# A mixture-of-experts tail re-spaced: a tile in every slot behind the convolution

## The chip, the cores and the metric

The kernel runs on one core of a Trainium2 chip. The metric is device time in microseconds (us); before the change three runs gave 2500.91, 2502.84 and 2506.38, so the median is 2502.84. Lower is better.

## The reference

The input x is (4, 64, 64, 256) in fp32. Two layers follow each other, and both add to their input:

```python
# 1: deformable 3x3 convolution on the normalised input
off  = conv3x3(x, offset_kernel) + offset_bias          # 27 numbers per pixel
mask = sigmoid(off[..., 18:])
gyx  = base + 1 + patch + off[..., :18]                 # where each tap samples
bil  = einsum('bhwkg,bhwkgc->bhwkc', w, xp[b, ys, xs]) * mask   # 4 corners per tap
x    = x + bil.reshape(..., 9*256) @ kernel + bias
# 2: mixture of 8 experts, the best 2 per token
t    = layernorm(x)
p    = softmax(t @ router_w.T);  rw, re = top_k(p, 2)   # rw scaled to sum 1
y    = sum over the two: rw * (gelu(t @ w1[e] + b1[e]) @ w2[e] + b2[e])
out  = x + t + y
```

## The kernel before, in words

The 16384 pixels are 32 blocks ("supers") of 512 tokens, each of four columns of 128 tokens. Every engine runs one long program that is written out as a loop over slots, 0 to END, and in each slot it does a fixed list of things, if they are due. A slot is an order and no time: engines meet only at semaphores. The first 576 slots (SLOTS) each carry one convolution step, 18 to a block: GpSimd (POOL) issues two indirect gathers of corners into a ring of five slots (L461), ScalarE (ACT) scales the first corner (L561), VectorE (DVE) adds the other three (L888), TensorE (PE) transposes the result one slot later (L1041), ACT copies it (L566), and PE multiplies it by the convolution weights three slots later (L969). POOL may gather for a slot when DVE has finished the slot five before.

The experts' work goes by nine groups of blocks (GROUPS), of which (20,24), (24,28), (28,31) and (31,32) matter here. Group (28,31) is three blocks, group (31,32) is one. For each group DVE routes and sorts the tokens; then POOL *scatters* the rows into a buffer sorted by expert (L479, two DMAs for each column of 128 tokens). The sorted rows are read in *tiles* of 256 rows (L429, on SyncE's queue, three slots ahead of use, three buffers). There are 164 tiles in all. Tile i with slot x does this:

- slot x: PE transposes the rows (L1031, the X_TURN step); an early tile also has its first expert matrix copied by ACT (L596)
- slot x+1: ACT copies the transposes (L583); for a late tile DVE copies the expert matrix instead (L839 reads the expert's number, L840 copies twice 128x512)
- slot x+2: PE multiplies by the first matrix (L1057, "first product")
- slot x+3: ACT applies gelu (L577)
- slot x+4: PE multiplies by the second matrix and adds the bias (L1010, L1013, "second product"), ACT copies the result out (L606), and SyncE writes it to DRAM (L418)

A *result* of one column of tokens ("comb") is then: POOL gathers the two expert rows (L493), into three buffers, ACT prepares the sum (L601), DVE adds the two (L849), SyncE writes the output (L411). In a slot each engine keeps a fixed order. DVE: expert matrix of the tile, result, root (slot 582 for the last block), norm (584), routing of a group, convolution sums. POOL: corner gathers, scatters, results. SyncE: outputs, tile results, tile loads. PE: last block's transposes and routing (L983, L989, L993, L1000, L1001), second product, transposes of a new tile, convolution, first product.

`schedule()` computes all slots from the tables at lines 42 to 48. A tile group starts four slots after its last scatter; its tiles are STEPS slots apart; its results begin COMB_LAGS slots after its last tile and wait on POOL until all of the group's tiles are in DRAM; scatters begin SCATTERS slots after the group's last convolution block.

`bank()` gives each tile its PSUM banks. While the convolution runs, a tile's first and second product share bank 5:

```python
    if i < FIRST_LATE:
        return {4: 4, 5: 5, 6: 5}[n]
    return n if i % 2 == 0 else {4: 2, 5: 3, 6: 0}[n]
```

so that the first product of a tile waits until the result of the tile before is copied out. From tile FIRST_LATE on, tiles alternate between two sets of three banks that the convolution no longer needs, and DVE, not ACT, copies their expert matrix. In the kernel before, FIRST_LATE is 132.

Slots before the change: tiles 120 to 139 (group (24,28)) stand in slots 560 to 602, at first 2.2 apart (129 in 580, 130 in 582, 131 in 584, 132 in 586, 133 in 589); tiles 140 to 155 in 603 to 618; tiles 156 to 163 in 619 to 626. Scatters of (28,31) stand in 586 to 591, of (31,32) in 596 and 597. Results of (20,24) stand in 570 to 589, of (24,28) in 609 to 624, of (28,31) in 625 to 636, of (31,32) in 637 to 640.

## Time and profile before

| | |
|---|---|
| median of three runs | 2502.84 us |
| the profiled execution | 2501.8 us, span of the trace 2500.0 us |
| PE busy | 2301.5 us (92%) |
| PEld busy | 2058.6 us (82%) |
| DVE busy | 1968.1 us (79%) |
| POOL busy | 1691.1 us (68%) |
| ACT busy | 1549.1 us (62%) |
| mean granted TensorE clock | 0.981 of full speed |

The shares are means over stages. Up to about 2250 us the 16 DMA engines are busy nearly without a break, since the convolution's gathers keep them so; after that their share is a half to two thirds. The last matmul is at 2470 us, and the last 30 us are results. The change touches what stands between 2200 and 2470 us. A row of the timeline tells, in brackets, how long the engine had been idle before the instruction, and what ended the idle time.

### The profile page before, as it was taken

The numbers are of one execution on the slowest core, as the hardware profiler recorded it, in microseconds if no ns is written. First come the engines' busy times: TensorE is split into PE (matmuls) and PEld (weight loads), VectorE is DVE, ScalarE is ACT, GpSimd is POOL, SyncE is SP. The second block draws the span as 40 slices with busy tenths as digits, with TensorE's granted clock in tenths as the row PEclk, the third lists the DMA queues.
The fourth block names the chain that finished last, engine by engine and source line by source line (L and its number), as shares of the span: only waits on it lengthen the run. The fifth ranks groups of instructions, "written<-read, shape, count | busy, mean of one in ns | idle before, by whom it ended". The sixth has DMA issues, their size and how long they took to land.

```text
span 2500.0 us, 48980 instructions
## 1 busy us (share of the span) xinstructions
PE 2301.5 (92%) x14358; PEld 2058.6 (82%) x14358; DVE 1968.1 (79%) x5904; ACT 1549.1 (62%) x3744; POOL 1691.1 (68%) x1703
## 2 busy tenths in 40 slices
PE   7799998978999999999999999999999998999795
PEld 6788888856898888889888987888878887888695
DVE  4789999867797789779987889778977988776243
ACT  4565555535666676667666676667666766666374
POOL 1657665776557777777777777777777777765445
PEclk9899999989999999999999999999999999999997
DMA  9999999989999999999999999999999999995465
GB/s 308 358 384 399 402 400 374 343 338 355 371 346 353 380 383 369 355 361 388 380 353 358 389 375 343 352 381 378 365 353 366 386 375 344 354 368 188 159 206 178
DMA packets 367330, 869.88 MB, mean 348 GB/s; under 512 B 49176, under 2 KB 178456, under 8 KB 366496
## 3 DMA queue, kind: packets, MB, share of 16 engines
q0 software_dynamic: 190464, 671.20, 71.8%
q1 hardware_dynamic: 175344, 193.96, 22.7%
q8 instruction: 124, 2.03, 0.3%
q10 hardware_dynamic: 1264, 1.59, 0.2%
q14 instruction: 134, 1.10, 0.1%
HBM read 729.67 MB, written 142.16 MB: 349 GB/s over the span
## 4 chain that ended last, share of the span: by engine, by line
PE 32%; DVE 29%; DMA 16%; POOL 11%; issue 7%; ACT 4%; ACTq 1%; SPq 0%; DVEq 0%; POOLq 0%
DMA arena<-corner_table,plan_st 12%; PE psum L969 12%; DVE arena L888 10%; DVE psum L888 8%; POOL arena L461 8%; PE psum L1057 6%; PE psum L1013 6%; PE psum L1041 3%; POOL usort L479 3%; DMA xin<-usort 2%; DVE acc L849 1%; PE psum L1031 1%; PE psum L1010 1%; PE psum L938 1%; DMA yg<-ysort,pos 1%
## 5 line engine op out<-in xcount | busy, mean ns | idle before, releaser
L461 POOL DMA_INDIRECT arena<-corner_table,plan_st x1152 | 1147.0, 996 | 504.7 <-issue 241.6
L969 PE MATMUL psum<-wc_sb,bt 128*128 128x256 f32 x4608 | 1106.3, 383 | 18.7 <-ACT bt L566 18.7
L969 PEld LDWEIGHTS psum<-wc_sb,bt 128*128 128x128 f32 x4608 | 847.5, 192 | 118.7 <-ACT bt L566 20.7
L888 DVE SCALAR_TENSOR_TENSOR psum<-arena,plan_st,psum 128x256 f32<-128x256 f32 x1788 | 742.2, 482 | 235.0 <-ACT psum L561 231.5
L561 ACT ACTIVATE psum<-arena,plan_st 128x256 f32<-128x256 f32 x894 | 402.3, 475 | 224.8 <-DMA arena<-corner_table,plan_st 177.2
L566 ACT ACTIVATE bt<-psum 128x512 f32<-128x512 f32 x576 | 339.3, 589 | 230.5 <-PE psum L1041 227.9
L1041 PE MATMUL psum<-ident,arena 128*128 128x128 f32 x2304 | 353.1, 276 | 61.8 <-DVE arena L888 45.7
L1041 PEld LDWEIGHTS psum<-ident,arena 128*128 128x128 f32 x2304 | 282.1, 142 | 147.1 <-DVE arena L888 77.6
L888 DVE SCALAR_TENSOR_TENSOR arena<-arena,plan_st,psum 128x256 f32<-128x256 f32 x894 | 386.5, 473 | 0.0
L888 DVE SCALAR_TENSOR_TENSOR arena<-arena,plan_st 128x256 f32<-128x256 f32 x774 | 315.5, 477 | 65.2 <-ACT arena L561 64.2
L493 POOL DMA_INDIRECT yg<-ysort,pos x256 | 248.8, 972 | 137.7 <-issue 74.4
L1013 PE MATMUL psum<-experts,tile_buf 128*128 x1312 | 330.9, 379 | 0.0
L1057 PE MATMUL psum<-tile_buf,wcur 128*128 128x128 f32 x2624 | 321.7, 276 | 9.0 <-issue 6.9
L479 POOL DMA_INDIRECT usort<-arena,pos x256 | 259.0, 1012 | 102.7 <-issue 77.7
L1057 PEld LDWEIGHTS psum<-tile_buf,wcur 128*128 128x128 f32 x2624 | 307.7, 193 | 10.4 <-issue 10.2
L577 ACT ACTIVATE tile_buf<-psum,experts 128x128 f32<-128x128 f32 x656 | 189.0, 379 | 128.9 <-PE psum L1057 128.7
L1013 PEld LDWEIGHTS psum<-experts,tile_buf 128*128 128x128 f32 x1312 | 226.4, 190 | 22.4
L561 ACT ACTIVATE arena<-arena,plan_st 128x256 f32<-128x256 f32 x258 | 123.7, 502 | 138.1 <-DMA arena<-corner_table,plan_st 137.6
L849 DVE SCALAR_TENSOR_TENSOR acc<-yg,tw,acc 128x256 f32<-128x256 f32 x256 | 123.4, 483 | 79.2 <-DMA yg<-ysort,pos 37.8
L596 ACT ACTIVATE wcur<-experts 128x512 f32 x264 | 152.2, 625 | 51.3 <-issue 51.1
L1010 PE MATMUL psum<-biases,picked 128*128 128x256 f32 x328 | 138.3, 422 | 12.1 <-ACT tile_buf L577 12.1
L606 ACT ACTIVATE tile_buf<-psum 128x512 f32<-128x512 f32 x164 | 96.4, 588 | 49.0 <-PE psum L1013 48.7
(112 smaller groups left out, 1942.5 us busy)
## 6 DMA issues: line engine op xcount, KB each, us to landing
xin<-usort SPq DMA_DIRECT2D x164, 256.0 KB
ysort<-tile_buf SPq DMA_DIRECT2D x164, 256.0 KB, 5.4
arena<-in_x SPq DMA_DIRECT2D x64, 512.0 KB, 12.2
corner_table<-arena SPq DMA_DIRECT2D x128, 256.0 KB, 9.8
arena<-corner_table,plan_st POOLq DMA_INDIRECT x1152, 7.1
out<-acc SPq DMA_DIRECT2D x128, 128.0 KB
usort<-xin SPq DMA_DIRECT2D x20, 256.0 KB
usort<-zeros SPq DMA_DIRECT2D x20, 256.0 KB, 7.7
```

The lines of the kernel that those rows point to most:

```text
L461: pool.indirect_dma_start(ring[r], None, tables[s // BLOCKS], bass.IndirectOffsetOnAxis(ap=plan_st[:, v // HU, CORNERS, v % HU:v % HU + 1] ...
L479: pool.indirect_dma_start(usort[SORT_IN[gi]], bass.IndirectOffsetOnAxis(ap=pos[:, gi % NG, col + kk:col + kk + 1], axis=0), u[s % UR][:, t ...
L493: pool.indirect_dma_start(yg[:, n % NYG, kk, :], None, ysort[gi % NG], bass.IndirectOffsetOnAxis(ap=pos[:, gi % NG, col + kk:col + kk + 1] ...
L561: act.activation(dst, ring[r][:, 0:C], ACT.Copy, scale=plan_st[:, v // HU, 0, v % HU:v % HU + 1]).then_inc(first_corner, 1)
L566: act.activation(bt[:, q % 2, :], psum[:, turn_bank(q), :], ACT.Copy).then_inc(bt_done, 1)
L577: act.activation(hid[:, i % 2, n:n + ROWS].rearrange("p (q a) -> p a q", a=2), psum[:, bank(i, 5), n:n + ROWS].rearrange("p (a q) -> p a q ...
L888: dve.scalar_tensor_tensor(out=dst, in0=ring[(2 * slot + t) % RING][:, q * C:(q + 1) * C], scalar=plan_st[:, v // HU, q, v % HU:v % HU + 1 ...
L969: ins = pe.matmul(psum[:, h, t * C:(t + 1) * C], bt[:, q % 2, n:n + P], wc_sb[:, w:w + C], start=False, stop=k9 == TAPS - 1 and k == KC - ...
L1010: pe.matmul(dst, picked[:, i % NW, h, :].to_broadcast([P, P]), biases[:, 0, :], start=True, stop=False, skip_group_check=True)
L1013: ins = pe.matmul(dst, hid[:, i % 2, n:n + P], experts[:, bass.ds(first + W2_AT + k * C, C)], start=False, stop=k == KC - 1, skip_group_ch ...
L1041: ins = pe.transpose(psum[:, turn_bank(q), n:n + P], bil[q % BILS][:, t, k * P:(k + 1) * P], ident[:])
L1057: ins = pe.matmul(psum[:, bank(i, 5), n:n + ROWS].rearrange("p (a q) -> p a q", a=2), wcur[:, i % NW, h, k * C + m * P:k * C + (m + 1) * P ...
```

## The change

Four numbers that set slots are changed, and the tile from which the spare banks are used.

```diff
-COMB_LAGS = (13, 13, 13, 13, 13, 13, 7, 7, 7)
-SCATTERS = (24, 24, 24, 24, 24, 24, 24, 28, 20)
+COMB_LAGS = (13, 13, 13, 13, 13, 8, 7, 7, 7)
+SCATTERS = (24, 24, 24, 24, 24, 24, 24, 25, 20)
...
         for j in range(tiles(g)):
-            x += STEPS[g] if j else 0
+            x += (STEPS[g] if x < SLOTS + LAG + 1 else min(STEPS[g], 1.0)) if j else 0
...
-FIRST_LATE = next(i for i, x in enumerate(TILE_SLOT) if x > SLOTS + LAG + 6)
+FIRST_LATE = next(i for i, x in enumerate(TILE_SLOT) if x > SLOTS + LAG)
```

Tiles up to 129 keep their slots. Tile 130 stands in slot 581, 131 in 582, and so on to 139 in 590; tiles 140 to 155 in 592 to 607, tiles 156 to 163 in 608 to 615. FIRST_LATE becomes 129. Scatters of (28,31) stand in 583 to 588, those of (31,32) stay in 596 and 597. Results of (20,24) stand in 565 to 584, of (24,28) in 597 to 612, of (28,31) in 614 to 625, of (31,32) in 626 to 629.

On PE, behind the first product of tile 129 (the second row of the piece of before). L1031 are the transposes of a tile, L1057 its first product, L1010 and L1013 a second product. Before:

```order
L1031 MATMUL psum<-ident,xin 128x128 x4
L1057 MATMUL psum<-tile_buf,wcur 128x128 x8
L1010 MATMUL psum<-biases,picked 128x256
L1013 ISA
L1013 MATMUL psum<-experts,tile_buf 128x256
L1013 ISA
L1013 MATMUL psum<-experts,tile_buf 128x256
L1010 MATMUL psum<-biases,picked 128x256
```

And now:

```order
L1031 MATMUL psum<-ident,xin 128x128 x4
L1057 MATMUL psum<-tile_buf,wcur 128x128 x8
L1024 TENSOR_LOAD tid
L1024 ISA x2
L1024 TENSOR_LOAD tid
L1024 ISA x2
L1031 MATMUL psum<-ident,xin 128x128 x4
L1057 MATMUL psum<-tile_buf,wcur 128x128 x8
L1010 MATMUL psum<-biases,picked 128x256
```

Before, the second product of tile 129 follows its first directly; now the transposes of tile 132 and the first product of tile 130 stand between them.

On POOL, from slot 583 on in the new order, where yg is a result's gather, usort1 takes the scatters of (28,31) and usort0 those of (31,32):

```order
 L479 DMA usort1<-arena,pos 5120x256 x4
 L493 DMA yg<-ysort2,pos 128x256 x2
-L479 DMA usort1<-arena,pos 5120x256 x8
-L493 DMA yg<-ysort2,pos 128x256 x2
 L479 DMA usort1<-arena,pos 5120x256 x4
 L493 DMA yg<-ysort2,pos 128x256 x2
-L479 DMA usort1<-arena,pos 5120x256 x8
+L479 DMA usort1<-arena,pos 5120x256 x16
 L479 DMA usort0<-arena,pos 5120x256 x8
 L493 DMA yg<-ysort0,pos 128x256 x32
```

Two results of (20,24) are left behind the first scatter, where three were, and sixteen scatters follow the last of them. The eight scatters of (31,32) are still the last thing ahead of the 32 gathers for (24,28).

On POOL, from the corner gathers of slots 557 to 565 (the first row) on, now:

```order
L461 DMA arena<-corner_table,plan_st 128x1024 x18
L493 DMA yg<-ysort,pos 128x256 x2
L461 DMA arena<-corner_table,plan_st 128x1024 x2
L493 DMA yg<-ysort,pos 128x256 x2
L461 DMA arena<-corner_table,plan_st 128x1024 x2
```

Before, the first row has x28 and reaches to slot 570. The first result's gathers, with their wait for tile 119 in DRAM, have moved ahead of the corner gathers of slots 566 to 570.

## Rows read from the trace of the kernel before

**Rows 1.** Stretches (us; busy by engine, granted clock, DMA share, GB/s)

```profile
2207.00:2298.00 91.00, 87.26 (x536) 78.23 (x536) 62.03 (x183) 61.52 (x159) 45.04 (x49) 0.98 0.76 266
...
2208.00:2211.00 3.00, 3.00 (x12) 2.44 (x11) 2.44 (x6) 0.36 (x1) 1.34 (x2) 0.59 1.03 406
...
2298.00:2374.00 76.00, 57.21 (x387) 51.39 (x388) 24.75 (x88) 31.41 (x99) 38.63 (x39) 0.96 0.52 170
2374.00:2462.00 88.00, 88.00 (x632) 82.47 (x631) 36.43 (x79) 62.18 (x187) 39.87 (x42) 1.00 0.68 202
```

**Rows 2.** The chain that ended last (start, length, what)

```profile
2298.96 1.80 PE psum L1057 x16
...
2331.65 3.56 PE psum L1057 x16
...
2339.22 1.80 PE psum L1057 x16
...
2367.89 1.79 PE psum L1057 x16
...
2374.31 1.79 PE psum L1057 x16
...
2461.90 1.78 PE psum L1057 x16
...
2491.23 2.67 DMA yg<-ysort,pos
```

**Rows 3.** PE by line, 2298.5 to 2374 us (busy, mean ns, idle before)

```profile
L1057 PE MATMUL psum<-tile_buf,wcur 128*128 128x128 f32 x192 | 25.2, 288 | 8.6 <-issue 6.9 <-ACT tile_buf L606 1.7
...
L1010 PE MATMUL psum<-biases,picked 128*128 128x256 f32 x22 | 9.4, 426 | 9.9 <-ACT tile_buf L577 9.9
L1031 PE MATMUL psum<-ident,xin 128*128 128x128 f32 x55 | 8.4, 275 | 0.9 <-DMA xin<-usort 0.9
L989 PE MATMUL psum<-rw,ut 128*128 128x8 f32 x16 | 1.9, 251 | 0.0
L983 PE MATMUL psum<-ident,arena 128*128 128x128 f32 x8 | 1.2, 273 | 0.0
```

**Rows 4.** Timeline of DVE: results, expert copies, positions

```profile
2328.99 1.00 DVE L849 SCALAR_TENSOR_TENSOR acc<-yg,tw,acc 128x256 f32<-128x256 f32 x2 [5.28 <-DMA yg<-ysort,pos]
...
2331.12 0.43 DVE L840 COPY wcur<-experts 128x512 f32 x1 [0.45 <-issue]
...
2341.44 0.22 DVE L822 TENSOR_TENSOR scan<-psum,base_ 128x64 f32<-128x64 f32 x1 [0.51 <-PE psum L1001]
...
2342.25 0.17 DVE L826 CAST pos<-posf 128x8 int32<-128x8 f32 x1
```

**Rows 5.** Timeline of POOL: late scatters

```profile
2331.31 1.08 POOL L479 DMA_INDIRECT usort<-arena,pos  x1 [0.31 <-issue]
...
2362.80 0.99 POOL L479 DMA_INDIRECT usort<-arena,pos  x1 [25.07 <-PE psum L1031]
...
2371.76 1.22 POOL L479 DMA_INDIRECT usort<-arena,pos  x1 [0.30 <-issue]
```

**Rows 6.** Timeline of PE at 2208 us: a wait

```profile
2207.79 0.66 PE L1031 MATMUL psum<-ident,xin 128*128 128x128 f32 x4 [3.04 <-DMA xin<-usort]
```

**Rows 7.** Timeline of POOL: last corner gather of slots 565 and 575

```profile
2208.70 0.94 POOL L461 DMA_INDIRECT arena<-corner_table,plan_st  x1 [0.30 <-issue]
...
2255.76 0.94 POOL L461 DMA_INDIRECT arena<-corner_table,plan_st  x1 [0.30 <-issue]
```

**Rows 8.** SyncE's queue: tile 119 goes to DRAM

```profile
2214.93 0.37 SPq L418 DMA_DIRECT2D ysort<-tile_buf  x1
```

**Rows 9.** Its line, 2150 to 2300 us: landing

```profile
DMA to landing us min/median/max: 2.3/5.1/7.8
```

**Rows 10.** DMA issues, 2205 to 2235 us (count, median us to landing)

```profile
arena<-corner_table,plan_st POOLq DMA_INDIRECT x15, 8.7
```

**Rows 11.** Timeline of ACT: first corners of slot 575

```profile
2271.96 0.90 ACT L561 ACTIVATE psum<-arena,plan_st 128x256 f32<-128x256 f32 x2
```

## The prediction, made before the result was known

> **What bounds the kernel now.** I read the stretches first, then the chain of waits, then the lines of PE in the stretch that stands out, and last the timelines of the engines that PE waits for there. In the stretches [rows 1] the reader is to see three stages. From 2207 to 2298 us PE is busy 87.26 of 91 us: the last convolution steps and the tiles between them are bound by PE. From 2374 to 2462 us it is busy all 88 us. Between the two it is busy 57.21 of 76 us, with the DMA engines at 0.52: here the kernel waits for itself. The chain [rows 2] dates the tiles by their first products: tile 129 at 2298.96, tile 141 at 2374.31, tile 162 at 2461.90. The last 21 steps are 87.59 / 21 = 4.17 us a tile, which is PE's own work; the twelve before took 75.35 us, 6.28 a tile.
>
> The lines of PE [rows 3] say what it waits for: 9.9 us for gelu, because in that order a tile's second product follows its first directly; 1.7 us for the copy out of a shared bank; 0.9 us for a tile's rows; and one hole of 6.9 us. That hole belongs to DVE: it stood 5.28 us before a result whose gathers POOL had issued behind scatters, and the expert copy for tile 133 came only after it, ending at 2331.55 [rows 4]; PE went on at 2331.65. The first product after the hole took 3.56 us instead of 1.80 [rows 2].
>
> **What the change gives, step by step.** PE's work between the first products of tiles 129 and 141 is 12 x 4.17 = 50.0 us, and the last block's transposes and routing on top, 1.9 + 1.2 [rows 3] and two short sums, 3.3 in all by their starts. The stretch holds 22 L1010 (two a tile), so 11 second products, one fewer than first products (about -1.9), and 55 L1031 (four a tile), 1.75 transposes more (+0.8, at 0.44 from start to start). That is 52.2 us, against 75.35 measured: 23.2 us are waiting or a slower clock. The named waits are 19.4 [rows 3], the slow product 1.8, and the rest the modelled ends of matmuls.
>
> The new order removes all of these causes. From slot 580 each slot holds the second product of one tile, the transposes of another and the first product of a third, as from 2374 us on, so gelu has 2.2 us of other PE work or more to finish in. From tile 130 on banks are not shared with the tile before. Tile 129 itself cannot come earlier: its first product waits until tile 128's result leaves the shared bank, as now. And the results that stand behind scatters are two instead of three, the last behind eight scatters and not twenty, so it is gathered about when DVE comes to it. So 23.2 us is the gross gain, and I look for what is late next.
>
> *The last block's sort, in slots 595 to 599.* POOL's eight scatters of (31,32) wait for DVE's positions in slot 595; they were far ahead of the results of (24,28) and now stand right before them. From the end of the first product in slot 594: DVE copies an expert matrix (1.6 us, as from the end of L849 at 2329.99 to 2331.55) and computes positions (2341.44 to 2342.42, 1.0) [rows 4]; eight scatters take from 2362.80 to 2372.98, 10.2 us [rows 5]; the second gather of the first result starts 1.3 us later and lands in 2.67 [rows 2]; DVE then does that result and the expert copy of tile 145, 2.6 us by the rows at 2328.99 [rows 4]. With 0.2 for wake-ups that is 19.6 us. PE, meanwhile, has slot 595 (2.2 us, no second product, since slot 591 has no tile), three full slots of 4.17, and 2.4 us of slot 599 until it needs that copy: 17.1 us. PE waits 2.5 us. Behind the blocked result on DVE only expert copies and results queue up, and one more slot's slack swallows them; on SyncE the tile load behind its output waits too, but is due 8 us later. Bounds: nothing, if DVE is ahead, and 5 us, if the gather lands as late as tile results do at the median [rows 9].
>
> *The clock.* After 3.04 us of idle PE the granted clock was 0.59 over three us [rows 6, 1], and the first product at 2331.65 cost 1.8 us more [rows 2]. A wait of 2.5 us is near that; I take 0.8, between 0 and 1.8.
>
> *Results of (20,24) eight slots behind their tiles.* POOL ends the corner gathers of slot 565 at 2209.6 [rows 7] and now waits for tile 119 in DRAM: issued 2214.93 [rows 8], landing 2.3 to 7.8, median 5.1 [rows 9], so at 2220.0. From there it has the corner gathers of ten slots and the gathers of eight results, 36 DMAs at 1.25 us, and ends at 2265.0, where it ended at 2256.7 [rows 7]. A corner gather lands in 8.7 us [rows 10], so the last one at about 2272.5, and ACT takes it at 2271.96 [rows 11]. So it is late by half a us; at the landing's ends 2 us early and 3.3 us late. PE runs one slot of some 4.3 us behind DVE there and covers most of it. I take 1 us, bounds 0 and 3.3.
>
> *Free of charge.* The expert copies of tiles 129 to 131 move from ACT to DVE, which is busy a third of this stretch (24.75 of 76 us) [rows 1]. POOL's 24 scatters of (28,31), 30.7 us at 1.28 each [rows 5], and the two results between them, 5 us, can start once the result of slot 581 is gathered, some 12 us ahead of tile 129's first product: they end near 2323 and land by 2327. The load of tile 140, which waits for them, stands in SyncE's slot 589, where PE is 7.2 tile steps and most of the routing behind tile 129, about 2329: 2 us in hand, and two slots more until PE wants the rows; were both gone, each us later would be a us lost. From the first product of tile 141 the order is what it was, slot by slot, to the end; the tail behind the last tile stays as it is.
>
> What the copies do to POOL is one place to weigh. The scatter that started during an expert copy took 1.08 us where one beside it took 0.99 [rows 5]: 0.1 us. The Trainium skill, SBUF — State Buffer, section on SBUF's two separate sides, says that an fp32 copy on VectorE locks GpSimd out of a shared pair of ports, so that it cannot write descriptors until the copy ends. By that rule each of four copies during the eight scatters would hold POOL up to its 0.43 us, 1.7 us in all, and PE's wait in slot 599 would be 4.2 us; the trace so far bears out a quarter of that at most.
>
> Sum: 23.2 - 2.5 - 0.8 - 1.0 = 18.9 us. The profiled execution took 2501.8 us, 1.0 under the median of the three runs, so 2482.9, and as a median 2484.
>
> **The rivals.**
> A. *Nothing is late next.* The wait in slot 599 and the gathers cost nothing: 2502.8 - 23.2 = 2480. For it: both costs are within 3 us of zero. Against it: POOL's ten us of scatters in one piece right before the results.
> B. *The new order does not overlap.* If a tile from 129 to 140 still costs what the spare-bank tiles cost now, (2367.89 - 2339.22) / 5 = 5.73 us [rows 2], because loads, copies or expert numbers and not the order set the pace, twelve steps take 11 x 5.73 + 4.17 + 3.3 = 70.5 us, 4.9 less than now: 2498. Against it: the same instructions, one tile a slot, ran at 4.17 for 21 tiles with PE busy all the time.
> C. *The gather loop, slower.* Place: POOL, slots 565 to 575. A result's gathers now stand between corner gathers, and DVE adds the result before the sums of its slot, which free the ring. One turn of the five-slot ring is then 2.5 us for two corner gathers, 2.5 for the result's, the landing, and about 4.4 for ACT and DVE: with 8.7 [rows 10] that is 18.1 us or 3.6 a slot, under PE's 4.3. It decides from a landing of 12.1 us on; ten slots at 6.2 us, which a landing of 21.6 would make, cost 19 us and eat the whole gain. At 25 us it would be 6.9 a slot, 26 us, so 7 us net slower: 2510. For it: the DMA engines are full there (share 1.03 at 2208 us [rows 1]). Against it: a landing of more than twice what the trace has.
>
> **How the numbers follow.** Forecast 0.62, A 0.16, B 0.12, C 0.05; 0.05 for mixtures between the forecast and no change. What a measurement of this kernel can tell from no change is 0.2%, 5 us. Forecast and A are faster; B at 4.9 us is on the edge, half and half; C is slower. Faster 0.88, same 0.07, slower 0.05. The forecast's own bounds are 23.2 less 0 and less 10.1 (5 + 1.8 + 3.3), so 2479.6 to 2489.7; the range goes 2 us below for the spread of the runs and on towards B: 2477 to 2496.
>
> **What would show it.** Right: first products 4.2 us apart from tile 130 on, the 9.9 us of waits for gelu and the 6.9 us hole gone, PE's busy share in the 60 us behind the first product of tile 129 above 0.9; one idle time of 2 to 3 us on PE ended by DVE's expert copy, with DVE waiting for a result's gather and POOL's eight scatters just before; convolution sums ending where they did, within 2 us. Wrong: first products 5.7 us apart (B), POOL late and DVE waiting for ACT's first corners between 2225 and 2275 us (C), or a wait at PE's first product of tile 140 for its rows. The prediction falls if the gain is under 12 us or over 25.

## The result and the profile after

The changed kernel took 2492.64 us (median of 5 runs, 2488.63 to 2495.05), the kernel before beside it 2502.84 (2498.97 to 2506.38); the ratio is 0.9966, 95% interval 0.9954 to 0.9979. In a second comparison it was 0.9947 (0.9927 to 0.9966). So the change makes the kernel 8.5 to 13 us faster by these ratios (10.2 and 11.8 by the medians), where 18.9 were forecast. The direction was right and the time lies in the range; the prediction said that it falls if the gain is under 12 us, and by both medians and the first ratio it is.

The profiled execution took 2490.64 us, with a span of 2488.8. Its stretches (stretch, busy time of PE, PEld, DVE, ACT and POOL, granted clock, DMA share, GB/s), to be read against [rows 1]:

```profile
2207.00:2298.00 91.00, 86.16 (x531) 77.00 (x531) 65.19 (x190) 59.65 (x153) 55.12 (x58) 0.98 0.80 281
2298.00:2374.00 76.00, 72.63 (x514) 66.61 (x514) 25.49 (x92) 42.43 (x135) 32.01 (x33) 1.00 0.55 177
2374.00:2450.00 76.00, 73.31 (x515) 68.86 (x516) 34.54 (x76) 50.55 (x153) 37.95 (x39) 0.98 0.70 212
```

PE is busy 72.63 of the 76 us in which it was busy 57.21: the overlap works. PE by line in the changed kernel, 2301 to 2455 us (busy, mean ns, idle time before), against [rows 3]:

```profile
L1057 PE MATMUL psum<-tile_buf,wcur 128*128 128x128 f32 x560 | 69.9, 279 | 3.5 <-issue 2.9 <-ACT tile_buf L606 0.7
...
L1010 PE MATMUL psum<-biases,picked 128*128 128x256 f32 x66 | 27.5, 417 | 0.1
L1031 PE MATMUL psum<-ident,xin 128*128 128x128 f32 x128 | 19.3, 273 | 0.0
L989 PE MATMUL psum<-rw,ut 128*128 128x8 f32 x16 | 2.0, 257 | 0.9 <-ACT ut L611 0.9
L983 PE MATMUL psum<-ident,arena 128*128 128x128 f32 x8 | 1.3, 286 | 1.5 <-ACT ut L611 1.0 <-DVE arena L857 0.5
```

The 9.9 us of waits for gelu (L1010) and the hole of 6.9 us are gone. What is left are a wait of 2.9 us at one first product, and waits at L983 and L989, the last block's routing, that were not there before.

**The ledger.** I cut both traces at the same first products: of tile 119 (POOL has then not yet reached slot 565, where the new order begins), of 129, 141, 144, 145 and 163. The lengths are differences of the starts of L1057 on PE's timeline; "again" is the profile of a second measure of the same kernel.

| stretch, us | before | changed | again | gain (+) or loss, changed / again | forecast |
|---|---|---|---|---|---|
| 119 to 129, end of the convolution | 95.99 | 99.47 | 97.43 | -3.5 / -1.4 | -1.0 |
| 129 to 141, spare banks | 75.35 | 55.26 | 56.06 | +20.1 / +19.3 | +23.2 |
| 141 to 144 | 12.57 | 12.57 | 12.58 | 0 | 0 |
| 144 to 145, wait for the sort | 4.20 | 7.23 | 7.29 | -3.0 / -3.1 | -2.5 |
| 145 to 163, with the half clock | 74.70 | 76.53 | 75.06 | -1.8 / -0.4 | -0.8 |
| 163 to the end | 34.39 | 35.58 | 35.44 | -1.2 / -1.1 | 0 |
| sum | 297.20 | 286.64 | 283.86 | +10.6 / +13.3 | +18.9 |

Three rows miss: the spare banks gave 3 to 4 us less, the end of the convolution cost up to 2.5 more, the end of the kernel about 1. Their places in the changed kernel, on PE's timeline (start, length, instruction, idle time before it and what ended that):

```profile
2310.75 0.66 PE L983 MATMUL psum<-ident,arena 128*128 128x128 f32 x4 [0.46 <-DVE arena L857]
...
2320.83 0.66 PE L983 MATMUL psum<-ident,arena 128*128 128x128 f32 x4 [0.99 <-ACT ut L611]
...
2330.96 1.95 PE L989 MATMUL psum<-rw,ut 128*128 128x8 f32 x16 [0.94 <-ACT ut L611]
...
2369.46 1.95 PE L1057 MATMUL psum<-tile_buf,wcur 128*128 128x128 f32 x16
...
2376.69 3.50 PE L1057 MATMUL psum<-tile_buf,wcur 128*128 128x128 f32 x16 [2.87 <-issue]
```

The first three rows are the last block's routing, two turns of transposes (L983) and the product with the router (L989): three waits of half a us to one us, 2.4 in all, the first for DVE's norm (L857), the other two for ACT's copy of the transposes (`ut`, L611). The last two rows are tiles 144 and 145 and the sort. Its whole chain stands in the changed kernel's rows of DVE and POOL:

```profile
2359.26 0.17 DVE L826 CAST pos<-posf 128x8 int32<-128x8 f32 x1
...
2374.18 1.00 DVE L849 SCALAR_TENSOR_TENSOR acc<-yg,tw,acc 128x256 f32<-128x256 f32 x2 [9.11 <-DMA yg<-ysort,pos]
2375.42 0.43 DVE L840 COPY wcur<-experts 128x512 f32 x1 [0.24 <-issue]
```

```profile
2359.71 0.98 POOL L479 DMA_INDIRECT usort<-arena,pos  x1 [34.30 <-DVE pos L826]
...
2368.77 0.97 POOL L479 DMA_INDIRECT usort<-arena,pos  x1 [0.30 <-issue]
2370.05 0.99 POOL L493 DMA_INDIRECT yg<-ysort,pos  x1 [0.30 <-issue]
2371.34 0.96 POOL L493 DMA_INDIRECT yg<-ysort,pos  x1 [0.30 <-issue]
```

DVE gives the positions at 2359.43, POOL then issues eight scatters in one piece and only after them the two gathers of the next result; DVE stands 9.11 us before that result, and the expert copy that PE needs comes after it.

### The profile page after: what moved, and what is told of

Same layout as the page of the kernel before. It is cut to its first block, busy times and chain, and to the rows that moved or that the text cites. A ratio compares the mean times of both kernels' runs of the same rounds, so it can differ in the third digit from the quotient of the medians.

```text
span 2488.8 us, 48996 instructions
## 1 busy us (share of the span) xinstructions
PE 2300.8 (92%) x14358; PEld 2060.1 (83%) x14358; DVE 1969.1 (79%) x5910; ACT 1546.0 (62%) x3738; POOL 1692.1 (68%) x1703
## 4 chain that ended last, share of the span: by engine, by line
PE 30%; DVE 29%; DMA 19%; POOL 10%; issue 7%; ACT 4%; ACTq 1%; SPq 1%; DVEq 0%; POOLq 0%
DMA arena<-corner_table,plan_st 14%; PE psum L969 11%; DVE arena L888 10%; DVE psum L888 8%; POOL arena L461 7%; PE psum L1057 6%; PE psum L1013 6%; PE psum L1041 3%; DMA xin<-usort 3%; POOL usort L479 2%; DVE acc L849 2%; PE psum L1031 1%; DVE stats L628 1%; ACT psum L561 1%; PE psum L1010 1%
## 5 line engine op out<-in xcount | busy, mean ns | idle before, releaser
L566 ACT ACTIVATE bt<-psum 128x512 f32<-128x512 f32 x576 | 339.4, 589 | 239.5 <-PE psum L1041 234.7
L1041 PE MATMUL psum<-ident,arena 128*128 128x128 f32 x2304 | 352.7, 276 | 69.6 <-DVE arena L888 51.9
L1041 PEld LDWEIGHTS psum<-ident,arena 128*128 128x128 f32 x2304 | 282.2, 142 | 153.7 <-DVE arena L888 79.7
L1013 PE MATMUL psum<-experts,tile_buf 128*128 x1312 | 331.1, 380 | 0.0
L1057 PE MATMUL psum<-tile_buf,wcur 128*128 128x128 f32 x2624 | 323.1, 277 | 3.9 <-issue 2.9
L1057 PEld LDWEIGHTS psum<-tile_buf,wcur 128*128 128x128 f32 x2624 | 309.3, 193 | 4.7 <-issue 4.5
L1013 PEld LDWEIGHTS psum<-experts,tile_buf 128*128 128x128 f32 x1312 | 226.6, 191 | 22.5
L849 DVE SCALAR_TENSOR_TENSOR acc<-yg,tw,acc 128x256 f32<-128x256 f32 x256 | 123.5, 483 | 75.1 <-DMA yg<-ysort,pos 38.3
L1010 PE MATMUL psum<-biases,picked 128*128 128x256 f32 x328 | 138.3, 422 | 2.2 <-ACT tile_buf L577 2.0
L1031 PE MATMUL psum<-ident,xin 128*128 128x128 f32 x656 | 100.5, 276 | 20.3 <-DMA xin<-usort 18.5
```

Source lines behind the costliest of these rows:

```text
L566: act.activation(bt[:, q % 2, :], psum[:, turn_bank(q), :], ACT.Copy).then_inc(bt_done, 1)
L849: dve.scalar_tensor_tensor(out=acc[:, n % NACC, :], in0=yg[:, n % NYG, kk, :], scalar=tw[:, gi % NG, t, kk:kk + 1], in1=acc[:, n % NACC, : ...
L1013: ins = pe.matmul(dst, hid[:, i % 2, n:n + P], experts[:, bass.ds(first + W2_AT + k * C, C)], start=False, stop=k == KC - 1, skip_group_ch ...
L1041: ins = pe.transpose(psum[:, turn_bank(q), n:n + P], bil[q % BILS][:, t, k * P:(k + 1) * P], ident[:])
L1057: ins = pe.matmul(psum[:, bank(i, 5), n:n + ROWS].rearrange("p (a q) -> p a q", a=2), wcur[:, i % NW, h, k * C + m * P:k * C + (m + 1) * P ...
```

## Experiments

All stretches are cut as in the ledger. The spread of a kernel's runs is 4 to 18 us, so an edit worth 3 us is read from the stretches of one profile each, and the times say whether the whole agrees. Medians were taken on several chips, each beside the kernel before on the same chip; across chips the ratios compare.

| kernel | median us | ratio to before (95% interval) | 119-129 | 129-163 | 163-end |
|---|---|---|---|---|---|
| before | 2502.8 to 2505.2 | 1 | 95.99 | 166.82 | 34.39 |
| changed, first measure | 2492.64 | 0.9966 (0.9954-0.9979) | 99.47 | 151.59 | 35.58 |
| changed, again | 2491.40 | 0.9947 (0.9927-0.9966) | 97.43 | 150.99 | 35.44 |
| routing copies first | 2484.78 | 0.9919 (0.9899-0.9939) | 97.59 | 147.49 | 35.40 |
| scatters spread | 2484.65 | 0.9915 (0.9893-0.9937) | 98.61 | 147.08 | 35.44 |
| results from slot 567 | 2489.78 | 0.9925 (0.9902-0.9948) | 96.93 | 151.04 | 33.50 |
| copies and spread | 2482.48 | 0.9910 (0.9892-0.9928) | 99.51 | 145.24 | 35.41 |
| all three | 2478.72 | 0.9910 (0.9893-0.9927) | 95.81 | 145.04 | 33.86 |
| all three, again | 2480.68 | 0.9910 (0.9894-0.9925) | 98.25 | 145.32 | 33.58 |
| results earlier alone | 2494.38 | 0.9973 (0.9960-0.9985) | 102.09 | 158.23 | 35.51 |
| spacing and banks alone | 2497.97 | 0.9974 (0.9961-0.9988) | 94.10 | 164.63 | 34.25 |
| scatters earlier alone | 2512.86 | 1.0036 (1.0023-1.0048) | 96.85 | 177.55 | 34.68 |
| results and spacing | 2495.31 | 0.9965 (0.9953-0.9978) | 97.28 | 161.97 | 35.59 |
| scatters and spacing | 2495.86 | 0.9971 (0.9958-0.9984) | 95.92 | 161.35 | 34.60 |

**The changed kernel again**, as the measure beside the next three.

> The changed kernel as it is, as the measure for the runs beside it. Both theories expect 2489 to 2495 us, and the same places late: the first product of tile 129 some 2.8 us later than in the kernel before, GpSimd idle for 9.8 us ahead of the gather of slot 565's second half, the first product of tile 145 some 7.2 us behind that of tile 144.

It came at 2491.40 us, with POOL idle 10.61 us in slot 565 and tile 145 7.29 us behind 144. The first product of tile 129 stood only 1.4 us later than before, not 2.8.

**1. The copies of the routing turns first.** Behind the convolution, ACT's copies of `ut` (L607 to L611) move from the end of its slot to its start, ahead of the step that copies expert rows:

```diff
+            def turn_copies(slot):
+
+                for k in range(KC):
+                    if (s := super_at(slot, TURN + 2 * k + 1)) is not None:
...
+                if slot >= SLOTS:
+                    turn_copies(slot)
                 if (i := TILE_AT.get(slot - PICK)) is not None:
...
-                for k in range(KC):
-                    if (s := super_at(slot, TURN + 2 * k + 1)) is not None:
...
+                if slot < SLOTS:
+                    turn_copies(slot)
```

> Behind the convolution ScalarE copies the product of a routing turn (ut) ahead of its gelus and result copies of the slot, instead of behind them. Theory 1 (order within a slot): the waits of PE at the two routing products (0.46, 0.99 and 0.94 us, with restarts 2.6 to 2.9 us) are there because PE puts the next turn first in its slot and ScalarE the copy that it needs last in its own; they vanish and the kernel is 2 to 2.6 us faster than the changed one. Theory 2 (ScalarE is full): the same time is taken from the gelus that now stand behind the copy, the second products wait on ScalarE instead, and the time is the same within 0.8 us.

129 to 141 fell from 56.06 to 52.59 us, near the 52.2 that the prediction had worked out as PE's pure work there. The medians fell by 6.6 us, more than the stretches show, and the two intervals overlap. The second turn and the product with the router (L983 and L989 are L990 and L996 here) no longer wait for ACT; first PE, then ACT of this kernel:

```profile
2317.25 0.60 PE L990 MATMUL psum<-ident,arena 128*128 128x128 f32 x4
...
2326.07 1.85 PE L996 MATMUL psum<-rw,ut 128*128 128x8 f32 x16
```

```profile
2312.37 0.62 ACT L593 ACTIVATE tile_buf<-psum 128x512 f32<-128x512 f32 x1
2313.12 0.60 ACT L616 ACTIVATE tile_buf<-psum 128x512 f32<-128x512 f32 x1
2313.61 0.59 ACT L547 ACTIVATE ut<-psum 128x512 f32<-128x512 f32 x1
```

and ACT of the changed kernel, where the copy of the second turn ends at 2320.77 and PE goes on at 2320.83:

```profile
2319.05 0.61 ACT L583 ACTIVATE tile_buf<-psum 128x512 f32<-128x512 f32 x1
2319.69 0.60 ACT L606 ACTIVATE tile_buf<-psum 128x512 f32<-128x512 f32 x1
2320.18 0.59 ACT L611 ACTIVATE ut<-psum 128x512 f32<-128x512 f32 x1
```

In both the copy stands right behind a tile's result copy; but by its place in the program that result is now the one of the tile before, so it is one tile step earlier. Theory 1 holds for the two waits on ACT; the third, the first turn's for DVE's norm, stays (0.28 us here). The 3.5 us are those of one pair of profiles. Over the four profiles with the changed kernel's slots there and late copies, 129 to 141 is 55.26 to 56.13 us (mean 55.70), over the four with early copies 52.59 to 53.49 (53.21): 2.5 us, as theory 1 had it, and the wait for DVE makes the spread within each four. Nothing came back on gelus, as theory 2 would have it (0.1 us of waits at the second products, as before the edit).

**2. The last block's scatters spread.**

```diff
-SCATTERS = (24, 24, 24, 24, 24, 24, 24, 25, 20)
-SCATTER_STEPS = (2, 2, 2, 2, 2, 2, 1.9, 0.5, 0.5)
+SCATTERS = (24, 24, 24, 24, 24, 24, 24, 25, 21)
+SCATTER_STEPS = (2, 2, 2, 2, 2, 2, 1.9, 0.5, 2)
```

> The eight scatters of the last block's sort go two each into slots 597, 599, 601 and 603 instead of four each into neighbouring slots, between the result gathers. Theory 1 (the sort stands in one lump): GpSimd's 10.2 us of scatters in a row hold up the result gathers, DVE waits 9.1 us for one of them, and the expert copy of tile 145 stands behind it; spread out, the first product of tile 145 starts within 4.6 us of that of tile 144 instead of 7.2, at 1.78 us instead of 3.50, and the kernel is 4 to 5 us faster than the changed one. Theory 2 (the result gathers are behind anyway): DVE waits for the gathers of the results as long as before in several pieces, PE's wait is cut up and not cut down; the gain is under 1.5 us, and the sort being ready later costs at the tiles of (31,32).

PE of this kernel at tiles 144 and 145, 4.19 us apart and without a wait:

```profile
2369.59 1.95 PE L1057 MATMUL psum<-tile_buf,wcur 128*128 128x128 f32 x16
...
2373.78 1.95 PE L1057 MATMUL psum<-tile_buf,wcur 128*128 128x128 f32 x16
```

and POOL and DVE, where the first result's gathers now follow two scatters and the result is done 6.4 us earlier, with tile 144 at the same time within 0.2 us:

```profile
2361.12 1.00 POOL L479 DMA_INDIRECT usort<-arena,pos  x1 [0.30 <-issue]
2362.43 0.99 POOL L493 DMA_INDIRECT yg<-ysort,pos  x1 [0.30 <-issue]
```

```profile
2367.73 1.00 DVE L849 SCALAR_TENSOR_TENSOR acc<-yg,tw,acc 128x256 f32<-128x256 f32 x2 [2.65 <-DMA yg<-ysort,pos]
2368.97 0.43 DVE L840 COPY wcur<-experts 128x512 f32 x1 [0.24 <-issue]
```

144 to 145 gave 3.1 us, 129 to 163 gave 3.9, and the median fell by 6.8, again with intervals that overlap. Theory 1 holds; the tiles of (31,32) did not wait for their later sort. The half clock that theory 1 counted in was not in the second profile of the changed kernel either, so the edit could not take it away there.

**3. Results of (20,24) in slots 567 to 584.**

```diff
-COMB_STEPS = (2, 2, 2, 2, 2, 1.3, 1, 1, 1)
-COMB_LAGS = (13, 13, 13, 13, 13, 8, 7, 7, 7)
+COMB_STEPS = (2, 2, 2, 2, 2, 1.17, 1, 1, 1)
+COMB_LAGS = (13, 13, 13, 13, 13, 10, 7, 7, 7)
```

> The results of (20,24) go into slots 567 to 584 instead of 565 to 584, nothing else moves. Theory 1 (the wait): in slot 565 GpSimd asks for the rows of tile 119, which have not landed, and stands 9.8 us; the corner gathers behind it come late and the convolution pays 2.8 us. Two slots later tile 119 has landed: the 9.8 us fall under 2, the first product of tile 129 comes at about 2299 instead of 2301.6 us, and the kernel is 2 to 3 us faster than the changed one. Theory 2 (the pace): result gathers and corner gathers in turn need 5.0 us a slot of DMA time whatever the wait; the same gathers in fewer slots crowd more, the first product of tile 129 stays at 2301.5 to 2303 us and the time is that of the changed kernel or up to 1.5 us more.

POOL's wait fell to 0.91 us, but 119 to 129 only by 0.5 us, and the times do not differ. Its first product of tile 129 stood at 2306.66, later than expected by either theory, because this execution reached tile 119 at 2209.73 already, before anything that moved. Whether the wait is the price was asked twice more: the two other edits without this one, and all three.

> The best kernel so far without its first edit: results of (20,24) back in slots 565 to 584, the spread scatters and the early copies of the routing turns stay. Theory 1 (GpSimd's wait of 9.7 to 10.6 us in slot 565 costs the end of the convolution): the wait comes back, 119 to 129 rises from 95.8 to 97.4 to 99.5 us, the stretch from the first product of tile 119 to the end from 274.7 to 276.3 to 278.5, and the time is some 2 us over that with all three edits (2480 to 2482 us). Theory 2 (that wait is cover for other work): 119 to 129 stays under 96.5 us and the times are the same within 1 us.

> The kernel with the three edits together once more, for a second measure of it. If the edit of the results' slots saves what the traces show, the time is 2476 to 2481 us and its ratio to the kernel before 0.990 or less, where without that edit it was 0.991; in the profile 119 to 129 is 95 to 97 us and GpSimd's wait ahead of the first result gather under 4 us. If that edit saves nothing, the ratio is 0.991 to 0.993 and the wait gone is not to be seen in 119 to 129, which is then 97.4 to 99.5 us.

POOL ahead of the first result gather: first with the two edits, then with all three, then all three again:

```profile
2223.87 0.95 POOL L493 DMA_INDIRECT yg<-ysort,pos  x1 [10.54 <-issue]
```

```profile
2219.94 0.95 POOL L493 DMA_INDIRECT yg<-ysort,pos  x1 [2.31 <-issue]
```

```profile
2223.18 0.95 POOL L493 DMA_INDIRECT yg<-ysort,pos  x1 [2.12 <-issue]
```

119 to 129 took 99.51, 95.81 and 98.25 us, the ratios are 0.9910 three times. The two edits alone came out near what theory 1 of that run had (the wait back, 99.51 and 2482.48 us). The second measure of all three came out as expected of an edit that saves nothing: ratio 0.9910, 98.25 us, with POOL's wait gone. Over all profiles the stretch took 97.3 to 102.1 us where results begin in slot 565 (seven profiles, mean 98.9), 95.8 to 98.3 from 567 (three, 97.0) and 94.1 to 96.9 from 570 (four, 95.7): some 3 us by the means.

Where those 3 us arise can be read from PE's convolution transposes (L1041). From the transposes of step 559 to those of step 569 it is 40.5 to 40.6 us in the four profiles from slot 570 and 40.7 to 41.3 in the three from 567. From slot 565 it is 40.1 to 41.3 in four profiles, but 45.3, 45.2 and 47.7 in the changed kernel, in that with two edits and in that with the results alone moved. POOL's wait was 9.7 to 10.6 us in all seven. In these three POOL came back from it 10.0 to 10.1 us behind the transposes of step 559, in the other four 7.1 to 7.9. The changed kernel's chain that ended last goes there through a corner gather that POOL issued behind its wait:

```profile
2233.24 8.71 DMA arena<-corner_table,plan_st
```

ACT stands before these corners, the convolution's copy (L566) stands behind them on ACT, and PE before that copy; first ACT, then PE:

```profile
2241.97 0.48 ACT L561 ACTIVATE psum<-arena,plan_st 128x256 f32<-128x256 f32 x1 [1.43 <-DMA arena<-corner_table,plan_st]
```

```profile
2243.11 0.63 PE L1041 MATMUL psum<-ident,arena 128*128 128x128 f32 x4 [0.82 <-ACT bt L566]
```

PE stood 3.0 us in three waits there, and the granted clock of 2245 to 2250 us was 0.67, where it was 1.00 in the kernel before. So POOL's wait cost 4.7 to 7.2 us in three of seven profiles and nothing in the other four. The second measure of the changed kernel is one of those four; its loss of 1.4 us is a piece at the lower clock (last section). That the third edit saves time is not shown: the two kernels that differ by it alone have one ratio, and three profiles from slot 567 without the loss are too few.

**4. All three edits.**

> The three edits together: results of (20,24) in slots 567 to 584, the last block's scatters two each into slots 597, 599, 601 and 603, the copies of the routing turns first on ScalarE. Taken from the first product of tile 119 on, so that what the convolution did before is left out, the profiles so far show 297.2 us to the end in the kernel before, 286.6 and 283.9 in the changed kernel, 281.5, 281.1 and 280.5 with one edit each. Theory 1 (three places, each its own wait): the savings add up to some 0.5 to 2.4, 3.1 and 3.5 us, the stretch is 275 to 277.5 us and the time about 8 us under that of the changed kernel. Theory 2 (one engine behind them all): with one wait gone the next stands at the same place, the stretch stays above 279.5 us.

The stretch from tile 119 to the end was 274.71 us, at 129 to 163 145.04: of the 3.5 and 3.9 us that the first two edits save alone, 6.0 remain together, since the first routing turn waits 1.14 us for DVE instead of 0.46 to 0.8. In the second measure the stretch was 277.1 us. Theory 1 holds for the first two edits. At 2478.72 and 2480.68 us these are the lowest medians, 24 and 22 us under the kernel before; by the ratios it is 9 us under the changed kernel's second measure, and level with the two edits without the third.

**5. The parts of the change alone.** The results, the spacing with the banks, the scatters, each put into the kernel before:

```diff
-COMB_LAGS = (13, 13, 13, 13, 13, 13, 7, 7, 7)
+COMB_LAGS = (13, 13, 13, 13, 13, 8, 7, 7, 7)
```

> The kernel before with the results of (20,24) alone eight slots behind the tiles; tiles every second slot and scatters of (28,31) from slot 586 as before. Theory 1 (the results stood among the scatters): the results are through at slot 584, ahead of the scatters of slots 586 to 591, so the wait of 6.9 us at the first product of tile 133 and the half clock behind it go; 129 to 141 falls from 75.4 to some 66 to 68 us, while 119 to 129 pays the 1.4 to 3.5 us that the changed kernel pays; in all 5 to 8 us faster than the kernel before. Theory 2 (the scatters alone make that wait): it stays within 1.5 us of 6.9, and the kernel is 1 to 3 us slower than before.

The 6.9 us wait is gone and 129 to 141 is 66.76 us, with 9.8 us of gelu waits left: theory 1. 119 to 129 cost more than expected (102.09), with the largest loss behind POOL's wait (47.7 against 40.5 us, experiment 3). By the times this part alone is 6.8 (ratio) to 8.7 us (medians) faster, most of what the whole change gives; its profile has only 1.4 us from tile 119 to the end (295.85 against 297.20), and its tile 119 came 5.7 us early. The two do not agree, and why stays open.

```diff
-            x += STEPS[g] if j else 0
+            x += (STEPS[g] if x < SLOTS + LAG + 1 else min(STEPS[g], 1.0)) if j else 0
...
-FIRST_LATE = next(i for i, x in enumerate(TILE_SLOT) if x > SLOTS + LAG + 6)
+FIRST_LATE = next(i for i, x in enumerate(TILE_SLOT) if x > SLOTS + LAG)
```

> The kernel before with a tile in every slot behind the convolution and spare banks from slot 580 alone; results of (20,24) in slots 570 to 589 and scatters of (28,31) from slot 586 as before, tile 140 in slot 595. Theory 1 (the results among the scatters keep their wait): 119 to 129 stays at 96 us, 129 to 141 falls by the waits for gelus and for banks, some 12 us, but keeps a wait of 5 to 8 us on expert copies that stand behind results on DVE: 62 to 65 us; the time is 8 to 12 us under that of the kernel before and no better than the changed kernel. Theory 2 (the spacing was all of it): 129 to 141 falls to the 55 to 56 us of the changed kernel with 96 us ahead of it, and the kernel is 1.5 to 3 us faster than the changed one.

129 to 141 took 65.84 us, near theory 1, but not for its reason: no expert copy stood behind a result. PE waited 4.7 us at the routing (1.8 for DVE's norm, 2.9 for ACT's copies) and 3.3 us for the rows of tiles 141 and 142, while POOL's last scatter of (28,31), with results between the scatters, started at 2345.83. Behind the stretch, at tile 142, it waited for the last block's sort and came back at half clock, so that 141 to 144 took 19.62 us instead of 12.57:

```profile
2365.40 0.66 PE L1031 MATMUL psum<-ident,xin 128*128 128x128 f32 x4 [1.18 <-DMA xin<-usort]
...
2368.14 0.66 PE L1031 MATMUL psum<-ident,xin 128*128 128x128 f32 x4 [2.09 <-DMA xin<-usort]
...
2380.38 3.75 PE L1057 MATMUL psum<-tile_buf,wcur 128*128 128x128 f32 x16 [3.52 <-issue]
```

The median fell by 5.2 us, less than the 8 to 12 expected; the profiled execution was 9 us over its own median.

```diff
-SCATTERS = (24, 24, 24, 24, 24, 24, 24, 28, 20)
+SCATTERS = (24, 24, 24, 24, 24, 24, 24, 25, 20)
```

> The kernel before with the scatters of (28,31) alone three slots earlier, from slot 583; the results of (20,24) stay in slots 570 to 589, tile 140 in slot 602. Theory 1 (scatters among results cost where they meet DVE's expert copies): more results now stand behind the scatters, the wait at the first products of tiles 132 to 134 stays or grows to 6 to 10 us, and nothing comes earlier, since tile 140 keeps its slot: the same time as before or up to 3 us slower. Theory 2 (the scatters are late for their tiles): tile 140 no longer waits for its rows and the kernel is 2 us or more faster.

9.7 us slower by the medians (9.0 by the ratio): the place was right, the size three times too small. The one hole became two, each with a first product at half clock behind it, and the routing's first turn waited 4.46 us for DVE's norm:

```profile
2324.79 3.75 PE L1057 MATMUL psum<-tile_buf,wcur 128*128 128x128 f32 x16 [5.78 <-DVE wcur L840]
...
2338.61 3.75 PE L1057 MATMUL psum<-tile_buf,wcur 128*128 128x128 f32 x16 [5.13 <-issue]
```

with DVE before them at results whose gathers stood among scatters:

```profile
2321.72 1.00 DVE L849 SCALAR_TENSOR_TENSOR acc<-yg,tw,acc 128x256 f32<-128x256 f32 x2 [7.70 <-DMA yg<-ysort,pos]
...
2333.47 1.00 DVE L849 SCALAR_TENSOR_TENSOR acc<-yg,tw,acc 128x256 f32<-128x256 f32 x2 [8.78 <-DMA yg<-ysort,pos]
```

**6. Two parts of three.** The changed kernel with the scatters (28 in place of 25 in the table) or the results (13 in place of 8) as before:

> The changed kernel with the scatters of (28,31) put back to slots 586 to 591, so that tile 140 stands in slot 595 behind three empty slots; the results eight slots behind the tiles and a tile in every slot stay. Theory 1 (the sort bounds the next tiles): with a tile in every slot PE reaches tile 140 before its rows are sorted and loaded, and the routing products stand closer together; 129 to 141 rises from 55 to 56 us to 58 to 62, the wait of the last block's sort stays, and the kernel is 2 to 6 us slower than the changed one (2494 to 2498 us). Theory 2 (three empty slots cost nothing): 129 to 141 stays under 57 us and the time is that of the changed kernel within 1.5 us, so the earlier scatters were not needed.

> The changed kernel with the results of (20,24) put back to slots 570 to 589; a tile in every slot and the scatters of (28,31) from slot 583 stay. Theory 1 (results and scatters must not share slots): 119 to 129 is back at 94 to 97 us, but the results of slots 583 to 589 stand between the scatters on GpSimd and between the expert copies on DVE; 129 to 141 rises from 55 to 56 us to 60 to 72, and the kernel is 4 to 14 us slower than the changed one. Theory 2 (the results' move only costs, at the end of the convolution): 129 to 141 stays under 57 us and the kernel is 1 to 3 us faster than the changed one.

Without the earlier scatters, 129 to 141 was 63.62 us and tiles 141 and 142 waited 1.04 and 2.39 us for rows; the sort's wait came at tile 142, and 141 to 144 took 19.18 us: theory 1 by the profile. By the times (0.9965) it cannot be told from the first measure of the changed kernel, and the profiled execution was 5 us over its own median, so the size is open. Without the earlier results, 129 to 141 was 64.85 us and DVE stood up to 7.16 us before results between scatters, but PE did not wait for expert copies as theory 1 had it. It waited at the routing, for DVE's norm, which stood behind such a result, and for ACT's copies:

```profile
2310.71 0.87 PE L983 MATMUL psum<-ident,arena 128*128 128x128 f32 x4 [3.89 <-DVE arena L857]
...
2322.75 0.66 PE L983 MATMUL psum<-ident,arena 128*128 128x128 f32 x4 [1.35 <-ACT ut L611]
...
2333.67 2.48 PE L989 MATMUL psum<-rw,ut 128*128 128x8 f32 x16 [1.68 <-ACT ut L611]
```

So theory 1 had the stretch right, and the wait's place on PE wrong. By the medians it is 3.2 and 4.5 us over the changed kernel, by the ratio (0.9971) not to be told from its first measure.

In 129 to 163 the parts alone give +8.6, +2.2 and -10.7 us, two pairs of them 4.9 and 5.5, all three 15.2. In that stretch the gain belongs to no part. What the profiles suggest is that the spacing makes the sort due earlier, the earlier scatters serve that, and the earlier results keep out of the scatters' way; the ratios (0.9965 to 0.9974, but for the scatters alone) lie too close together to confirm the sizes.

## Why the prediction was right and wrong

- **The gross gain of 23.2 us** was nearly right as PE's work: with the routing copies early the stretch took 52.59 to 53.49 us in four profiles, where 52.2 had been worked out. The change itself gave 20.1 and 19.3. The step that failed is the one that put the last block's transposes and routing into that work, "3.3 in all by their starts", with no wait. The rows for it [rows 3] were read where PE was idle between tiles, so ACT's copy, last in its slot, was always done when PE came to it (idle 0.0 in both). With the gaps gone PE waited 0.99 and 0.94 us for the copy and 0.46 us for DVE's norm; the copies' share is 2.5 us over four profiles against four (experiment 1). The prediction asked what is late next for DVE, POOL and SyncE, but not for the operands of the routing. In both profiles of the changed kernel this is the largest term missed.
- **The last block's sort**: 2.5 us forecast for the wait, 2.87 and 2.93 measured, with the chain that was described (experiment 2). Behind a wait of that size **the clock** was forecast at 0.8 between 0 and 1.8; both ends came (next section but one).
- What an expert copy does to POOL's scatters was weighed there. Of the eight scatters in the changed kernel those beside one of four copies took 0.97 to 1.06 us and the others 0.97, all eight 10.03 us, and PE waited 2.9 us. By the Trainium skill, SBUF — State Buffer, section "SBUF: two separate sides", VectorE's copy locks GpSimd out for its whole length, which had been worked out to a wait of 4.2 us; here the measurement decides, for hardly any cost. The prediction's own reading, 0.1 us, left out a row that it shows: the scatter of 1.22 us [rows 5] began 0.05 us behind this copy, so that row would have given a quarter of a us.

```profile
2371.71 0.43 DVE L840 COPY wcur<-experts 128x512 f32 x1 [0.60 <-issue]
```

- **Results of (20,24) eight slots behind** was the second step that failed: 1.0 us forecast, 3.5 and 1.4 measured. POOL's part came out to the half us: it waited until 2219.45 (forecast 2220.0) and ended slot 575's corner gathers at 2264.64 (2265.0):

```profile
2208.67 0.94 POOL L461 DMA_INDIRECT arena<-corner_table,plan_st  x1 [0.30 <-issue]
2219.45 0.95 POOL L493 DMA_INDIRECT yg<-ysort,pos  x1 [9.84 <-issue]
...
2263.62 1.02 POOL L461 DMA_INDIRECT arena<-corner_table,plan_st  x1 [0.30 <-issue]
```

The prediction then asked only whether the last corners, those of slot 575, would be late for ACT, with a landing of 8.7 us [rows 10]. The landing was no longer than that; the changed kernel's corner gathers between 2219 and 2266 us (count, median us to landing) show

```profile
arena<-corner_table,plan_st POOLq DMA_INDIRECT x20, 7.0
```

and ACT, which took slot 575's corners 2.8 us later than before (2274.74 against 2271.96 [rows 11]), came to them straight from other work. What was late were the corners of the first slots behind POOL's wait: there PE lost 4.8 us in the first profile and nothing in the second (experiment 3). The rest of the 3.5 and 1.4 us is the clock, at places that the change does not touch: behind the wait for tile 120's rows it was low in the kernel before and not in the first profile, which gives 1.4 us back, and behind step 569 it was low in the second profile alone, which costs 1.7. That the two sums lie within 2.5 us of the forecast is luck; the bound of 3.3 was passed by a little in the first profile. The sign that was named for being right, convolution sums that end within 2 us of before, missed in the first profile: the last transposes came at 2283.6 instead of 2280.8 us.
- **"The tail stays as it is"** missed by 1.1 to 1.2 us, and not in the work of the results: the program closes later behind its last sum (last section).
- **Rivals.** A's reason, nothing late next, did not come. B fell: behind the routing first products were 4.2 us apart (141 to 144 in 12.57). C named the right slots, but its loop did not set the pace: from 2219.45 to 2264.64 us POOL never stood longer than 0.31 us between two DMAs and so did not wait for the ring, and a slot with a result took 5.0 us because it has four DMAs at 1.25. What came of C's signs, ACT and DVE waiting for first corners, came from the one wait ahead of them.

Together: 3.1 and 3.9 us in 129 to 141, 2.5 and 0.4 more at the end of the convolution, 1.2 and 1.1 at the end, half a us more at the sort, and at the clock behind it 1.0 more in the first profile and 0.4 less in the second make the 8.3 and 5.6 us between the 18.9 forecast and the ledger's 10.6 and 13.3.

## What to carry to other kernels

When a change takes idle time out of the bounding engine, every step that reached it "for nothing" did so under that idle time: list each producer of each operand that it reads in the stretch, its place in its own engine's slot, and where the two places meet once the slots are shorter. Where several orders share a queue, try the parts together and apart: here one part alone lost 10 us and the three together won.

## What was not expected of the hardware

The clock behind one and the same wait. The stretch behind tile 145's wait in the first, then in the second profile of the same kernel (columns as above; the granted clock is the third number from the end):

```profile
2377.00:2381.00 4.00, 4.00 (x22) 3.91 (x21) 1.54 (x4) 0.00 (x0) 3.08 (x4) 0.65 0.99 292
```

```profile
2377.00:2381.00 4.00, 4.00 (x31) 3.73 (x30) 1.12 (x3) 0.77 (x4) 2.96 (x4) 1.00 1.02 332
```

PE had idled 2.87 and 2.93 us. Once it came back at the lower level, 1.2 GHz, for part of the stretch and the first product took 3.50 us, once it stayed at 2.4 GHz and took 2.02. Of the five waits of 2.87 to 2.93 us at this place over all profiles, two were followed by the lower level.

The same stands at tile 120's rows, ahead of everything that the change moves. PE idled 3.04 us there in the kernel before and again in the changed kernel; in the first the granted clock was 0.59 [rows 1], in the second it was full:

```profile
2208.00:2211.00 3.00, 3.00 (x19) 2.66 (x18) 2.19 (x6) 0.99 (x2) 1.31 (x2) 1.00 1.04 410
```

It does not take so long a wait: behind a product with the router at the end of step 569, for which PE waited 0.40 to 0.45 us in thirteen of the fourteen profiles and 0.99 in one, the granted clock was 0.50 to 0.66 over 3 to 4 us in eight of the thirteen and full in five, and from the transposes of step 569 to those of step 570 it was 8.7 us or 7.0. So at these places the lower clock is a chance of 1.4 to 1.7 us, not a price, and two profiles of one kernel can differ by it.

The closing of the program. From the end of DVE's last sum (L849) to the end of the span it was 6.6 to 6.7 us in all seven profiles with results from slot 565, 4.7 to 4.8 in the three from 567 and 4.9 to 5.5 in the four from 570, with the same work left to do; that makes the 1 to 2 us of the column "163-end". The last engine to finish is POOL, with its closing instruction, a DRAIN. DVE's last sums begin at 2474.57 us both in the kernel with the routing copies first and in the second measure of all three edits, SyncE is done at 2477.6 in both, and POOL's DRAIN begins at 2468.1 in the one and 2469.5 in the other (count, duration in ns, start):

```profile
L196 POOLq DRAIN  x1: 13843/13843/13843, 2468.1 to 2468.1; - x1
```

```profile
L196 POOLq DRAIN  x1: 10692/10692/10692, 2469.5 to 2469.5; - x1
```

It ends 9.3 us behind POOL's last gather in all seven profiles from slot 565, 7.4 in the three from 567, and 7.6 or 8.1 in the four from 570: the same for the same order on POOL, whatever else the run does. Why an order of long before the end changes it is open.

And the spread: tile 119's first product came between 2197.07 and 2212.22 us in profiles whose programs are the same up to there. The convolution ahead of the change moves a run's time by more than most edits here.
